# Scatters of a graph layer without a bound on their indices, each after its predecessor's landing

### What is the reference?

```python
t1 = x @ W1
msg = t1[src] + x[src] * x[dst] @ W2
msg = msg / (sqrt(out_deg[src]) * sqrt(out_deg[dst]))[:, None]
agg = segment_sum(msg, dst, n)
embed = where(in_cnt[:, None] > 0, t1 + agg, 0) + b
embed = leaky_relu(embed, 0.01)
embed = embed / maximum(norm(embed, axis=1), 1e-12)
out = layernorm(x + embed)
```

### Which lines change?

The scatters use the destination of the row itself as the index, so equal rows are all written; row 0 gets the destination of the tile's last row, and its row of x is gathered for that. Only tiles 1 to 15 (their row 0 is still out of range) and the last, padded tile keep the bound; the others have none. Each scatter waits for the landing of the one before it, and the sources' gathers stand between the two scatters of a pair. The third set of index rows in the setup goes away.

```diff
+        def scattered(t):
+            return s_scat[t % 4], 16 * (t // 4 + 1)
...
             def gather_dests(p):
                 if p >= DP:
-                    pool.wait_ge(s_scat[(p - DP) % 4], 32 * ((p - DP) // 4 + 1))
+                    pool.wait_ge(*scattered(2 * (p - DP) + 1))
...
-            def scatter(p):
-                pool.wait_ge(s_done, p + 1)
-                if p >= 4:
-                    pool.wait_ge(s_scat[p % 4], 32 * (p // 4))
-                for t in (2 * p, 2 * p + 1):
-                    if t >= USED:
-                        continue
-                    nc.gpsimd.indirect_dma_start(
-                        out, bass.IndirectOffsetOnAxis(ap=six[:, t, 0:1], axis=0), xd[:, t % KD, :], None,
-                        bounds_check=last_row, oob_is_err=False).then_inc(s_scat[p % 4], 16)
+            def scatter(t):
+
+                if t % 2 == 0:
+                    pool.wait_ge(s_done, t // 2 + 1)
+                if t >= 1:
+                    pool.wait_ge(*scattered(t - 1))
+                to = bass.IndirectOffsetOnAxis(ap=six[:, t, 0:1], axis=0)
+                if 1 <= t <= NF or t == USED - 1:
+                    ins = nc.gpsimd.indirect_dma_start(out, to, xd[:, t % KD, :], None, bounds_check=last_row, oob_is_err=False)
+                else:
+                    ins = nc.gpsimd.indirect_dma_start(out, to, xd[:, t % KD, :], None)
+                ins.then_inc(s_scat[t % 4], 16)
...
             for p in range(PAIRS):
-                scatter(p)
+                scatter(2 * p)
                 if p >= 2 and is_pair(p + XLEAD):
                     gather_sources(p + XLEAD)
+                if 2 * p + 1 < USED:
+                    scatter(2 * p + 1)
                 if p >= 2 and is_pair(p + DLEAD):
                     gather_dests(p + DLEAD)
...
-            nc.vector.tensor_scalar(rix[:, :, 1], cols[:, 1, :], float(N - 1), None, ALU.min)
-            setup(nc.vector.tensor_tensor(same[:, :], cols[:, 1, :], cols[:, 2, :], ALU.is_equal))
-            setup(nc.vector.memset(same[0:1, :], 1.0))
-            nc.vector.scalar_tensor_tensor(out=six[:, :, 0], in0=same[:, :], scalar=float(SKIP),
-                                           in1=cols[:, 1, :], op0=ALU.mult, op1=ALU.add).then_inc(s_rix, 1)
+            nc.vector.tensor_scalar(rix[:, :, 1], cols[:, 2, :], float(N - 1), None, ALU.min)
+
+            setup(nc.vector.tensor_copy(six[:, :, 0], cols[:, 2, :]))
+            nc.vector.memset(six[0:1, 1:NF + 1, :], SKIP).then_inc(s_rix, 1)
```

More of the change, by code:

```diff
@@ L170, in gnn_resnorm @@
             split_h = sb("split_h", [1, 3, D], BF16, stack=shared)
-            rows_i = sb("rows_i", [P, 3, 2, P], I32, stack=shared)
-            rows_f = sb("rows_f", [P, 3, 2, P], stack=shared)
+            rows_i = sb("rows_i", [P, 2, 2, P], I32, stack=shared)
+            rows_f = sb("rows_f", [P, 2, 2, P], stack=shared)
             rows_k = sb("rows_k", [P, 2, P], stack=shared)
@@ L175, in gnn_resnorm @@
             hilo_i = sb("hilo_i", [P, 2, 2, TILES], I32, stack=shared)
-            same = sb("same", [P, TILES], stack=shared)
         xs = sb("xs", [P, KX, D])
@@ L312, in _, with shifted_rows @@
                              ).then_inc(s_first, 16)
[L313 to L322, removed]
+            vecs = (src, dst)
+            def shifted_rows(vec, first, tiles, width):
+                return bass.AP(tensor=vec.tensor, offset=first * TE - 1, ap=[[TE, tiles], [1, width]])
+            for k, vec in enumerate(vecs):
+                sp.dma_start(rows_i[:, k, 0, :], shifted_rows(vec, 1, TOP, P)).then_inc(s_rows, 16)
+            for k, vec in enumerate(vecs):
+                sp.dma_start(rows_i[0:FULL, k, 1, :], shifted_rows(vec, TOP + 1, FULL, P)).then_inc(s_rows, 16)
             sp.dma_start(bb[:, :], b.rearrange("(o d) -> o d", o=1).to_broadcast([P, D])).then_inc(s_bias, 16)
-            sp.wait_ge(s_pads, 3)
-            for k, (vec, on) in enumerate(vecs):
+            sp.wait_ge(s_pads, 2)
+            for k, vec in enumerate(vecs):
                 last = USED - 1 - (TOP + 1)
[L327 to L331, removed]
+                sp.dma_start(rows_i[FULL:last, k, 1, :], shifted_rows(vec, TOP + 1 + FULL, last - FULL, P)).then_inc(s_rows, 16)
+                sp.dma_start(rows_i[last:last + 1, k, 1, 0:E_LAST + 1],
+                             shifted_rows(vec, USED - 1, 1, E_LAST + 1)).then_inc(s_rows, 16)
+                sp.dma_start(rows_i[REST - 1:REST, k, 1, 1:P],
+                             vec[0:P - 1].rearrange("(o e) -> o e", o=1)).then_inc(s_rows, 16)
             for c in range(AHEAD):
@@ L449, in _ @@
             for p in range(PAIRS):
-                scatter(p)
+                scatter(2 * p)
                 if p >= 2 and is_pair(p + XLEAD):
                     gather_sources(p + XLEAD)
+                if 2 * p + 1 < USED:
+                    scatter(2 * p + 1)
                 if p >= 2 and is_pair(p + DLEAD):
                     gather_dests(p + DLEAD)
-            for slot in range(4):
-                pool.wait_ge(s_scat[slot], 32 * (-(-(PAIRS - slot) // 4)) - (16 if slot == (PAIRS - 1) % 4 else 0))
+            for t in range(USED - 4, USED):
+                pool.wait_ge(*scattered(t))
         @block.scalar
@@ L607, in setup @@
                 dve.wait_ge(s_setup, done[0])
-            for k, pad in enumerate((PAD_SRC, PAD_DST, PAD_DST + 1)):
+            for k, pad in enumerate((PAD_SRC, PAD_DST)):
                 nc.vector.memset(rows_i[FULL:P, k, 1, :], pad).then_inc(s_pads, 1)
@@ L625, in _ @@
             setup(nc.vector.tensor_scalar(ps_cst[:, 0, :], cst[:, :], cn[:, 3:4], None, ALU.mult))
-            dve.wait_ge(s_rows, 15 * 16)
+            dve.wait_ge(s_rows, 10 * 16)
             nc.vector.tensor_copy(rows_f[:, :, :, :], rows_i[:, :, :, :]).then_inc(s_rows_f, 1)
@@ L853, in _ @@
                 bank, at = (ps[0], k * TILES) if k < 2 else (ps[1], 0)
-                nc.tensor.transpose(bank[:, at:at + TOP], rows_f[:, k, 0, :], ident[:, :]).then_inc(s_cols, 1)
-                nc.tensor.transpose(bank[:, at + TOP:at + TILES], rows_f[0:REST, k, 1, :],
-                                    ident[0:REST, 0:REST]).then_inc(s_cols, 1)
+                if k == 2:
+                    pe.wait_ge(s_rows_f, 2)
+                top = rows_f[:, k, 0, :] if k < 2 else rows_k[:, 0, :]
+                rest = rows_f[0:REST, k, 1, :] if k < 2 else rows_k[0:REST, 1, :]
+                nc.tensor.transpose(bank[:, at:at + TOP], top, ident[:, :]).then_inc(s_cols, 1)
+                nc.tensor.transpose(bank[:, at + TOP:at + TILES], rest, ident[0:REST, 0:REST]).then_inc(s_cols, 1)
             for k in range(BATCHES):
```

### What did one profiled run look like?

One profiled execution on the slowest core, in us unless ns is written; L12 is line 12 of the kernel. 1 busy time (PEld: TensorE's weight loads), 2 busy tenths in 40 slices (PEclk: granted clock), 3 DMA queues, 4 the chain that ended last, 5 costly groups with the idle time before them and its releaser, 6 DMA issues.

```text
span 1274.6 us, 16668 instructions
## 1 busy us (share of the span) xinstructions
PE 755.4 (59%) x3665; PEld 511.0 (40%) x3665; DVE 1049.4 (82%) x3727; ACT 869.1 (68%) x2192; POOL 956.4 (75%) x995
## 2 busy tenths in 40 slices
PE   3775000021122222232219999999999999999991
PEld 1442000010011111121106776776667767766670
DVE  6999999999999999999976666666676666666673
ACT  3797887778778777788875555556555555665553
POOL 7777777777777777777767777777777777777775
PEclk9898555555566666666659999999999999999996
DMA  8577999999999999999862333333444334434321
GB/s 296 175 274 252 369 416 372 389 397 334 381 371 351 394 349 355 354 342 346 324 247 87 105 109 111 116 115 114 119 119 118 119 117 121 120 118 120 115 93 68
DMA packets 87516, 292.93 MB, mean 230 GB/s; under 512 B 29265, under 2 KB 43962, under 8 KB 62584
## 3 DMA queue, kind: packets, MB, share of 16 engines
q1 hardware_dynamic: 32072, 116.46, 26.3%
q10 hardware_dynamic: 14368, 102.81, 19.5%
q0 software_dynamic: 40976, 72.60, 18.7%
HBM read 168.19 MB, written 128.72 MB: 233 GB/s over the span
## 4 chain that ended last, share of the span: by engine, by line
DVE 48%; PE 41%; DMA 4%; POOL 3%; ACT 2%; issue 2%; SPq 0%; ACTq 0%; POOLq 0%; DVEq 0%
PE ps L911 22%; DVE bst L724 19%; DVE xy L690 16%; PE ps L883 7%; PE ps L872 7%; DVE mv L699 4%; DMA out_dram<-xd,six 3%; PE ps L896 3%; DVE oh_lo L668 3%; POOL out_dram L420 2%; PE ps L905 2%; ACT xy L471 1%; DVE oh_hi L666 1%; DVE rstd L733 1%; PE ps L863 1%
## 5 line engine op out<-in xcount | busy, mean ns | idle before, releaser
L409 POOL DMA_INDIRECT look<-degree_root_table,tix x394 | 373.0, 947 | 120.2 <-issue 120.2
L471 ACT ACTIVATE xy<-xy,nmr,rstd 128x256 f32<-128x256 f32 (+1 forms) x783 | 404.3, 587 | 72.4 <-DVE nmr L713 68.9
L911 PE MATMUL ps<-w_sb,ab 128*128 128x256 f32 x1584 | 386.0, 399 | 0.0
L872 PE MATMUL ps<-xs,match 128*1 128x256 f32 x394 | 123.8, 397 | 436.8 <-ACT xs L528 278.6
L911 PEld LDWEIGHTS ps<-w_sb,ab 128*128 128x128 f32 x1584 | 305.5, 198 | 65.3 <-issue 24.6
L724 DVE BATCH_NORM_STATS2 bst<-xy 128x6 f32<-128x256 f32 (+1 forms) x783 | 266.1, 401 | 0.0
L420 POOL DMA_INDIRECT out_dram<-xd,six x197 | 198.3, 1007 | 64.9 <-issue 53.6
L390 POOL DMA_INDIRECT xs<-in_x_dram,rix x197 | 194.6, 988 | 60.8 <-issue 57.3
L690 DVE TENSOR_TENSOR xy<-xy,ps 128x2048 f32<-128x2048 f32 x98 | 222.9, 2274 | 0.0
L401 POOL DMA_INDIRECT xd<-in_x_dram,rix x182 | 174.2, 957 | 55.5 <-issue 55.5
L872 PEld LDWEIGHTS ps<-xs,match 128*1 128x1 f32 x394 | 17.3, 80 | 488.9 <-issue 488.4
(11 more groups left out here) (81 smaller groups left out, 926.2 us busy)
## 6 DMA issues: line engine op xcount, KB each, us to landing
xy<-in_x_dram SPq DMA_DIRECT2D x97, 1024.0 KB, 8.8
out_dram<-xy ACTq DMA_DIRECT2D x97, 1024.0 KB, 8.4
kr<-edge_keys SPq DMA_DIRECT2D x99, 128.0 KB, 3.2
look<-degree_root_table,tix POOLq DMA_INDIRECT x394, 6.0
xs<-in_x_dram,rix POOLq DMA_INDIRECT x197, 2.9
out_dram<-xd,six POOLq DMA_INDIRECT x197, 2.4
xd<-in_x_dram,rix POOLq DMA_INDIRECT x182, 2.9
xy<-in_x_dram SPq DMA_DIRECT2D x1, 672.0 KB, 8.8
```

Source lines behind the costliest of these rows:

```text
L409: nc.gpsimd.indirect_dma_start(look[:, t, k:k + 1], None, table, bass.IndirectOffsetOnAxis(ap=tix[:, t, k:k + 1], axis=0)).then_inc(s_look ...
L471: ins = nc.scalar.activation(xy[0:pc, slot, r, :], xy[0:pc, slot, r, :], ACT.Identity, scale=rstd[0:pc, slot, r:r + 1], bias=nmr[0:pc, slo ...
L872: nc.tensor.matmul(ps_c, match[:, t // 2 % NM, t % 2, 0:1], xs[:, t % KX, :], start=True, stop=True).then_inc(s_csum, 1)
L911: last = nc.tensor.matmul(acc, ab[:, q % NA, m, h, k, :], w_sb[:, m, k, :], start=False, stop=(h == 1 and m == 1 and k == KB - 1))
```

### How long did it take before?

| what | value |
|---|---|
| median of 3 runs | 1277.77 us |
| profiled execution | 1276.38 us, span 1274.6 us |
| busy: TensorE / VectorE / ScalarE / GpSimd | 755.4 / 1049.4 / 869.1 / 956.4 us |
| scatter instructions on GpSimd (L420) | 197, 198.3 us, mean 1007 ns |
| gathers of sources (L390) and destinations (L401) | 197 and 182, mean 988 and 957 ns |
| scatter, issue to landing | 2.4 us median |

### What was predicted before the run?

GpSimd was taken to bound the kernel where the change acts. 1277.8 us before, plus 75 (tail), 5 (four source-gather pairs) and 5 (first scatters), minus 6 (gather stage), gave 1357 us, range 1333 to 1375.

### Faster or slower?

The edit cost 9.4% of the run time.

The changed kernel takes 1397.43 us (median of 4 runs, 1393.03 to 1403.98) against 1277.56 us before (1276.86 to 1278.0): a ratio of 1.0943, 95% interval 1.0898 to 1.0988. It is slower by about 120 us. The profiled execution took 1396.24 us, with a span of 1394.4 us.

What follows compares the result with a forecast made beforehand.

Steps and rivals of the forecast that it cites:

- GpSimd's backlog: After the last gather, GpSimd stays behind ScalarE and issues 55 scatters without pause, one per 1.29 us, setting the end.
- The length of a step in the tail: In the tail, landing plus 0.25 us restart makes each scatter's period 2.65 instead of 1.29 us: 75 us over 55 scatters.
- Hidden in the gather stage: Two gathers between scatters cover the 2.4 us landing; dropping the bound saves 0 to 0.2 us a pair, about 6 us.
- Start and the four pairs with source gathers only: First scatters wait four times, 5 us; four pairs ahead of the tail wait once each, 5 us.
- The bound: In the gather stage, dropping it saves at most a scatter's 1.02 against a gather's 0.95 us, likewise for gathers right behind.
- More rows: The extra rows the scatters write for equal destinations should cost little; no size was given.

### Why the direction was right and the time was outside the range

**The main cause of the 120 us is the wait for the predecessor's landing, put on an engine whose issue sets the end.** With the new order of scatters and gathers but a wait for the landing four scatters back, and rows and bound as before, the kernel took 1277.11 us; with that wait one scatter back and nothing else changed, 1400.95 us. The prediction had this cause, but its sum of 79 us was 41 us short of the 119.8 us between the two spans: 18.6 in the tail, 17.0 in the gather stage and 5.2 in the two short stages around it.

**GpSimd's backlog: right.** The prediction said that GpSimd lags behind ScalarE when the gathers end and so carries every later wait to the end. After the change ScalarE is idle for the last four of forty slices, while GpSimd sends its last scatters a landing and a restart apart. ScalarE's last normalisation starts at 1257.7 us:

```profile
L575 ACT ACTIVATE xd<-xd,enm,ers x198: 583/583/590, 548.2 to 1257.7; 128x256 f32<-128x256 f32 x198
```

It ends at 1258.3 us, as before the change; the last scatter started 4.9 us after that before, and 124.8 us after it now.

**The length of a step in the tail: this failed.** The tail runs from the last gather to the last scatter. The prediction put a landing of 2.4 us plus a restart of 0.25 us before each of 55 scatters, 2.65 instead of 1.29 us, 75 us in all. Measured were 93.6 us. The landing was right (2.41 us), and so was the restart of odd scatters, the second of a pair (0.27 us). Even scatters, the first of a pair, took 0.76 us to restart, which makes steps of 3.17 us. They have a second wait, on ScalarE's last step, which had been met 99 to 125 us before the scatter started; but in the built program the scatter carries only one wait, here that one, and the landing's stood in an instruction of its own ahead of it. With the two waits swapped in the source, so that the landing's rode on the scatter, all steps but one were 2.66 to 2.70 us and the tail lost 14.6 us. That is most of the 18.6 us by which this term was too small. The rest is one scatter more in the tail than counted and a few long steps, such as 4.17 us from 1220.31 to 1224.48. The gaps of 0.30 us that the restart was estimated from stand before instructions whose waits had already been met; they do not hold the price of a separate wait that is still open.

The Trainium skill, "Perfetto Trace Analysis", section "Identifying Dependency Chains", says that an instruction with waits on several engines may have EventSemaphore instructions with the further conditions put ahead of it. The built programs here agree: one such instruction stands before each even scatter but the first, and which of the two waits it holds was worth 0.49 us a time in the tail.

**"Hidden in the gather stage": this failed too.** The gather stage runs from the fifth scatter to the last gather of destinations. The prediction took the landing as covered there, since two gathers make a scatter come about 3.8 us after its predecessor, and booked 6 us saved. The stage became 11.0 us longer (499.48 to 510.50). The distance was right (3.82 us), but the prediction held it against the median landing alone, and landings there are not all 2.5 us; the longest was 4.4, and before the change it had been 4.6. Adding up the idle time above 0.30 us ahead of the scatters in the timeline, 19 even ones waited 11.3 us, each after a landing of over 3 us, and 5 odd ones 0.8 us. With the waits swapped it was 4 even ones with 1.8 us and 9 odd ones with 2.5 us, and the stage took 501.53 us. So in this stage too the separate wait made most of the loss; these counts are of one execution each. The gathers of sources waited too, four times and about 118 us apart (4.0 us above 0.30, 2.5 with the waits swapped); why stays open.

**Start and the four pairs with source gathers only: undersized.** The prediction booked 5 us for the first four waits, where no gather stands between the scatters, and 5 us for one wait in each of the last four pairs that gather; 8.5 and 6.7 us were measured. At the start the first scatter took 3.6 us to land rather than 2.4, and two of the four waits stand before an even scatter; in the four pairs all four do.

**The bound: the gain is real and small.** The kernel with the wait one scatter back, but with the bound and the dropped rows of before, kept GpSimd busy for 380.5 us in the gather stage; the changed kernel for 376.5 us, 4.0 us less. A scatter took 1.013 and 0.993 us in the mean. Rows and bound differ at once between these two, but within the changed kernel the early scatters that keep the bound took 1.013 us at the median and those without it 0.988 us. The gain was lost in the waits.

**More rows: little cost, as said.** With the wait one scatter back, the kernel took 1400.95 us with the rows of before dropped and the bound kept, and 1397.43 us with all rows written and the bound gone, and the intervals of their ratios overlap.

**The landing itself.** The tail's 128 KB scatters landed 2.41 us after their start; GpSimd's own instruction took the first 0.97 us of it. The Trainium skill, "DMA: Bandwidth & Descriptors", section "Anatomy of one DMA — SWDGE (gpsimd) path", gives a DMA of this path a fixed cost of about 2.0 us plus bytes / 436 GB/s; for 128 KB that is 2.3 us, an estimate from that page. The trace agrees within about 0.1 us.

### What carries over to other kernels?

In this kernel a wait for the scatter just issued cost a landing each time, unless enough other issue work stood between: a wait four scatters back was free (1277.11 us) and one back cost 124 us more. Count the stages that have no such work, above all the tail, and compare the work with the longest landing of the trace plus the restart, and not with the median landing. Where an instruction has two waits, see in the built program which one rides on it, and let that be the one that comes last: here swapping two lines gave back 27 us.

### What was not expected of the hardware?

Where the wait for the landing stood in an instruction of its own ahead of a scatter, GpSimd started the scatter 0.76 us after the landing; where it rode on the scatter, 0.27 us after (tail steps of 3.17 and 2.68 us). With the waits swapped, the separate wait was the one met long before, and no such price is left. Where in GpSimd the 0.49 us pass is not shown by these runs.

The runs also spread more: 11 us over four executions of the changed kernel, against 1.1 us over four of the kernel before (2.9 us over thirteen later ones). The two other kernels with a wait one scatter back spread by 6.3 and 4.6 us over four. A wait for every landing may let the spread of the landings reach the end; no run shows that this is the reason.
